# Two loops over items, on five engines, written out as straight code

**Profile.** The page is one execution under the profiler, slowest core; times in us unless marked ns, Lnnn a source line. Parts: engine busy times, 40 slices in busy tenths (PEclk is TensorE's granted clock), DMA queues, the critical chain, the costliest instruction groups (busy, mean ns, idle before and its releaser), DMA issues.

```text
span 1540.6 us, 35504 instructions
## 1 busy us (share of the span) xinstructions
PE 1450.4 (94%) x10944; PEld 1392.1 (90%) x10944; DVE 978.4 (64%) x1440; ACT 1073.1 (70%) x2353; POOL 1072.9 (70%) x953
## 2 busy tenths in 40 slices
PE   4989999999999999999999999989899898999984
PEld 4889999999999999999999999989899898999963
DVE  3556666767666676766767667666566665667562
ACT  3577777777777777777877777767677676767662
POOL 4477776768677676877777777666667666777773
PEclk9999999999999999999999999999999999999997
DMA  6546646655665665576676665645466464654631
GB/s 166 115 101 125 141 106 121 139 108 108 120 137 104 122 138 104 122 155 143 133 128 130 137 139 105 132 94 113 97 107 129 94 117 96 104 132 96 106 64 42
DMA packets 141206, 179.84 MB, mean 117 GB/s; under 512 B 43440, under 2 KB 96816, under 8 KB 141104
## 3 DMA queue, kind: packets, MB, share of 16 engines
q1 hardware_dynamic: 141104, 178.64, 57.9%
HBM read 56.64 MB, written 11.24 MB: 44 GB/s over the span
## 4 chain that ended last, share of the span: by engine, by line
PE 77%; DMA 6%; SPq 5%; DVE 5%; issue 3%; ACT 2%; POOL 1%; DVEq 0%; ACTq 0%; POOLq 0%
PE proj L492 13%; PE proj L494 12%; PE proj L493 12%; PE sc L579 10%; PE pv L594 9%; PE pv L595 9%; PE sc L560 6%; DMA q_stack<-stage_hi 5%; PE sc L561 5%; SPq L403 3%; SPq L401 2%; PE sc L568 1%; DVE row_max L780 1%; DVE y_sb L853 1%; DVE stage_lo L799 1%
## 5 line engine op out<-in xcount | busy, mean ns | idle before, releaser
L905 POOL TENSOR_TENSOR e_lo<-e_ring,e_hi 125x448 fp32r<-125x448 f32 x768 | 906.6, 1196 | 386.9 <-ACT e_ring L712 274.7
L780 DVE TENSOR_REDUCE row_max<-sc 112x1 f32<-112x752 f32 x512 | 481.2, 940 | 387.9 <-PE sc L561 384.4
L709 ACT ACTIVATE e_hi<-sc 125x448 fp32r<-125x448 f32 x768 | 421.6, 549 | 199.4 <-PE sc L579 108.2
L712 ACT ACTIVATE e_ring<-sc 125x448 f32<-125x448 f32 x768 | 424.7, 553 | 0.2 <-POOL e_lo L905 0.2
L594 PE MATMUL pv<-e_hi,v_sb 125*65 125x224 f32 x1536 | 358.7, 269 | 3.3 <-POOL e_lo L905 3.2
L595 PE MATMUL pv<-e_lo,v_sb 125*65 125x224 f32 x1536 | 356.2, 267 | 0.0
L579 PE MATMUL sc<-q_stack,k_stack 128*125 128x224 f32 x1536 | 284.5, 277 | 17.0 <-ACT e_ring L712 16.7
L579 PEld LDWEIGHTS sc<-q_stack,k_stack 128*125 128x125 f32 x1536 | 232.7, 188 | 23.3 <-ACT e_ring L712 21.3
L492 PE MATMUL proj<-w_hi,c_hi 128*125 128x256 f32 x768 | 224.1, 292 | 22.6 <-POOL w_lo L894 14.2
L595 PEld LDWEIGHTS pv<-e_lo,v_sb 125*65 125x65 f32 x1536 | 211.1, 137 | 8.9
L493 PE MATMUL proj<-w_hi,c_lo 128*125 128x256 f32 x768 | 217.7, 284 | 0.0
(11 more groups left out here) (79 smaller groups left out, 2182.9 us busy)
## 6 DMA issues: line engine op xcount, KB each, us to landing
k_stack<-stage_hi SPq DMA_DIRECT2D x256, 187.5 KB, 4.3
k_stack<-stage_lo SPq DMA_DIRECT2D x128, 187.5 KB, 4.9
raw<-in_ctx_t SPq DMA_DIRECT2D x62, 375.0 KB, 3.4
q_stack<-stage_hi SPq DMA_DIRECT2D x256, 56.0 KB, 4.1
pv_wide<-pv_sb SPq DMA_DIRECT2D x128, 112.0 KB, 2.5
raw<-in_w_pieces SPq DMA_DIRECT2D x28, 256.0 KB, 3.0
q_stack<-stage_lo SPq DMA_DIRECT2D x128, 56.0 KB, 4.1
pv_wide<-inverse SPq DMA_DIRECT2D x64, 112.0 KB, 2.5
```

Of the source, the lines that this page charges most:

```text
L709: nc.scalar.activation(e_hi[:, c % 4, :], src, ACT.Exp, scale=SCALE).then_inc(e_hi_act, 1)
L712: nc.scalar.activation(e_ring[0:KEYS, c % 3, :], src, ACT.Exp, scale=SCALE).then_inc(exp_done, 1)
L780: nc.vector.tensor_reduce(row_max[0:QH, j // 2, qt, j % 2:j % 2 + 1], sc[0:QH, 0:2, 0:SPAN], AX.XY, ALU.max).then_inc(max_done, 1)
L905: nc.gpsimd.tensor_tensor(e_lo[:, c % 4, :], e_ring[0:KEYS, c % 3, :], f32(e_hi[:, c % 4, :]), ALU.subtract).then_inc(e_lo_pool, 1)
```

**Timings so far.**

- median of three runs: 1541.76 us
- profiled execution, its own time: 1542.67 us
- its span in the trace: 1540.6 us
- instructions: 35504
- mean granted TensorE clock: 0.983
- PE busy: 1450.4 us (94%), 10944 matmuls
- PE weight load busy: 1392.1 us (90%)
- ACT busy: 1073.1 us (70%)
- POOL busy: 1072.9 us (70%)
- DVE busy: 978.4 us (64%)
- share of PE in the chain that ended last: 77%
- share of "issue" in that chain: 3%
- instruction queues: 102 packets, 1.21 MB

**Computes.**

```python
def layer(query, key_value, Wq, bq, Wk, bk, Wv, bv, Wo, bo, gamma, beta):
    Q = _split_heads(query @ Wq.T + bq)          # (8, 16, 224, 32)
    K = _split_heads(key_value @ Wk.T + bk)      # (8, 16, 750, 32)
    V = _split_heads(key_value @ Wv.T + bv)
    scores = jnp.einsum('bhqd,bhkd->bhqk', Q, K) / np.sqrt(HEAD_DIM)
    attn = jax.nn.softmax(scores, axis=-1)
    ctx = jnp.einsum('bhqk,bhkd->bhqd', attn, V)
    out = ctx.transpose(0, 2, 1, 3).reshape(B, SQ, D) @ Wo.T + bo
    x = query + out
    mu = jnp.mean(x, axis=-1, keepdims=True)
    var = jnp.mean(jnp.square(x - mu), axis=-1, keepdims=True)
    return (x - mu) * jax.lax.rsqrt(var + LN_EPS) * gamma + beta
x = layer(x, ctx_1024, ...)   # layer 0
x = layer(x, ctx_1024, ...)   # layer 1, same keys' source
```

**Patch.** The generator `items` no longer opens loops: it yields the items 0 to 16 one after the other with whole numbers, and so every wait count and every address is a constant. The steps, their order, the tiles and the DMAs stay as they are.

```diff
-    SEGMENTS = [(0, 1), (1, 2), (2, B - 1), (B - 1, B), (B, B + 1), (B + 1, B + 2), (B + 2, ITEMS - 1),
-                (ITEMS - 1, ITEMS), (ITEMS, ITEMS + 1)]
-
-    def items(engine):
+    def items():
 
         pj0, raw0 = 0, len(FIRST) // 2
-        for lo, hi in SEGMENTS:
-            probe = Item(lo, lo, 0, 0)
-            assert probe.n_groups() % 2 == 0 and probe.n_raw() % 2 == 0
-            n_pj, n_raw = probe.n_groups() // 2, probe.n_raw() // 2
-            if hi - lo == 1:
-                yield Item(lo, lo, pj0, raw0)
-            else:
-                with engine.Fori(lo, hi) as i:
-                    yield Item(i, lo, i * n_pj + (pj0 - lo * n_pj), i * n_raw + (raw0 - lo * n_raw))
-            pj0 += n_pj * (hi - lo)
-            raw0 += n_raw * (hi - lo)
+        for i in range(ITEMS + 1):
+            it = Item(i, i, pj0, raw0)
+            assert it.n_groups() % 2 == 0 and it.n_raw() % 2 == 0
+            pj0 += it.n_groups() // 2
+            raw0 += it.n_raw() // 2
+            yield it
...
-            for it in items(sp):
-
-                value = (lambda v: v) if isinstance(it.i, int) else sp.snap
+            for it in items():
+
+                value = int
...
-            for it in items(pe):
+            for it in items():
```

More of the change, by code:

```diff
@@ L731, in _ @@
             act.wait_ge(selectors_loaded, 16 * 2 * GROUP)
-            for it in items(act):
+            for it in items():
                 for g in range(UNITS):
@@ L859, in _ @@
                     split_lo(0, n // 2, kind, m, FIRST_AT[n])
-            for it in items(dve):
+            for it in items():
                 for g in range(UNITS):
@@ L942, in _ @@
             nc.gpsimd.memset(eps[:, :], LN_EPS).then_inc(zeroed, 1)
-            for it in items(pool):
+            for it in items():
                 for g in range(UNITS):
```

**Outcome.** The edit saved 1.3% of the run time.

Written out, the kernel takes 1522.52 us (four runs, 1521.56 to 1526.07) against 1543.24 us for the kernel before in the same comparison; the ratio is 0.9871, with an interval of 0.9837 to 0.9905. That is 20.7 us less.

A forecast was written before the change was run, and what follows sets the result against it. PE was taken to bound the kernel where the change acts. From 1541.8 us, about 24 us lost on PE's path in the second loop were subtracted, with under 1 us from the first, giving 1518 us, range 1510 to 1528.

The forecast's parts named there:

- The cause it named: Second loop's four jumps back: ScalarE's next-round code not there, so it stands 3.7 us and PE loses 3.6 us and more.
- The size of the second loop: Items 10 to 14: five items fall from 471.8 us to 445 to 450 us, so 22 to 27 us go.
- The clock: Second loop: PE's granted clock, 0.98 over a 96.00 us stretch, falls for a while around each ScalarE stand.
- writing out the other loops: First loop: PE busy 89.44 of 90.00 us an item, so loop end and register counts give back under 1 us.
- The way to slower: Ten formerly looped items each stand once for code, 5.5 us each; adds 33 us, giving 1575 us; slower had chance 0.05.

**Why the prediction was nearly right, and where it missed.**

**The cause it named was the cause.** It held that ScalarE stood still, with nothing to wait for, at each jump back of the second loop because its code was not there, and that PE lost time behind it. That is the main cause of the measured gain of 20.7 us. ScalarE's second loop, 305 instructions, lay over four 8 KB blocks of code by the distances of the packets, and in every round five packets of code were fetched and ScalarE stood twice, 1.94 and 3.69 us around the jump traced; the item with the jump took 95.5 us where 89 to 90 is PE's own time. Four kernels show it. With both loops kept and ScalarE's code only shifted by 40 idle instructions, the kernel took 1513.05 us against 1541.06 and the stands were gone, with twenty packets of code fewer. With the shift chosen so that the first loop lay badly and the second well, the time was 1541.11 us, the first loop's five items took 476.4 us in place of 450.0, and the second's 446.7 in place of 471.8. With ScalarE alone written out it took 1515.19 us. With every engine but ScalarE written out it took 1550.29 us and kept all four pairs of stands. Two things the prediction didn't see. It named one stand a jump, of 3.7 us, where there are two, 5.6 us together. And four is also the number of jumps of the first loop, so what placed the loss in the second was the time of its items, and not the count. Why one loop stood and its twin did not it left open; the place in the code is the answer.

The two loops' jumps differ in the trace of the kernel before. At each of the second loop's four, 305 instructions back, a packet of code starts 3 instructions behind the jump, and ScalarE stands, 1.94 and 3.69 us at the one traced. The first loop's jumps, 309 instructions back, bring no packet at all and no stand.

**The size of the second loop was right, a little low.** The sum brought the second loop's items down to the first loop's and took 22 to 27 us off, 24 in the middle. The stretch of five items gave 21.5 us in the kernel after, but 25.3 us when the stands alone were taken away by the shift. The whole kernel fell by 28 us with the shift.

**The clock was read rightly.** The prediction let the granted clock fall for a while behind each stand. In the kernel before it stood at 0.50 of full speed four times in the second loop, for 3.4 to 6.8 us, each time from within or just behind ScalarE's second stand. With the shift it did so not once in that loop, and where the first loop was the badly placed one it did so four times there. Of the 25.3 us that the shift took off the five items, 7.5 are PE's busy time on the same matmuls (451.20 to 443.74 us), which is the clock, and 17.8 are PE's idle time.

**The step that missed: writing out the other loops was put at nothing.** The prediction said that the first loop would give back under 1 us, since its end costs nothing, and its sum had no term for a cost of straight code there. That the loop cost nothing is right; that straight code costs nothing is not. The first loop's five items went from 449.97 to 455.40 us. The second loop's took 446.51 us in the kernel with the shift and 450.28 us written out. Whether ScalarE is written out or not, the straight code of the four other engines costs 7 us (1515.19 against 1522.52) to 9 us (1541.06 against 1550.29). Most of it is PE's: with ScalarE and PE written out 1520.94 us, with all but PE 1514.73 us. PE's two loops ran with no packet of code; straight, PE brings 90 packets of 16 KB in place of 45 or 46. In the kernels with PE written out, PE waits 13.5 to 15.1 us for the copies into the query stack, in the others 7.8 to 9.2 us. In the items of the two former loops its wait for VectorE's low parts grew as well, from 2.5 to 6.3 us. The likely way is that code packets hold up some of the copies' packets: copies that met one took 4.4 us in the mean and the others 3.9. But no run here took the packets away and left the straight code, so that link is argued, not shown, and what lengthened the wait for VectorE stays open. A hint was there beforehand: items 7 to 9, straight code in the kernel before, took 275.78 us, or 91.9 each, where the first loop's took 90.0, though the change from one layer to the next lies in them too.

The two errors had opposite signs: the gain was 2 to 4 us larger than thought and the cost 7 us larger than nothing. So 1518 us was forecast and 1522.5 measured. That they offset each other is luck: with the cost left out, as the prediction had it, the time would have been 1513 to 1515 us, as in the kernels without PE's straight code, 3 to 5 us under the forecast.

**The way to slower did not come.** It put one stand of 5.5 us on each item written out. ScalarE's straight code shows none: the code queue that it shares with VectorE, GpSimd and SyncE brings 65 packets in the run, in the loops' items too, and nowhere in the trace after does ScalarE stand without a releaser.

**What to carry to other kernels.**

When one of two like loops is slower per round, look for an engine that stands without a releaser just behind the jump, and for packets in the instruction queues inside the loop; here the slow loop brought five a round and its twin none. The cure need not be to write loops out: here 40 idle instructions ahead of the loop, on one engine, gave 28 us, and writing out everything gave 21, as PE's straight code took some 6 us back. Write out only the engine that stands, or move its loop to where it lies over fewer blocks, and check the place again after every edit ahead of the loop.

**What the runs showed of the hardware.**

- ScalarE's loops of 309 and 305 instructions ran with no fetch where they lay over three 8 KB blocks (by the distances of the packets). Over four, both fetched five packets of 8 KB a round and stood twice behind the jump: 1.94 and 3.69 us, 5.6 us together, at the one traced in the second loop, and up to 2.0 and 3.8 us in the first.
- PE's loops ran with no fetch as well: no packet in its code queue from 264 to 641 us and from 989 to 1391 us in the kernel before.
- A loop's cost hangs on its place: moving the first loop by 93 instructions in the same code made its four items with a jump 96.2 to 97.1 us long in place of about 90.
- GpSimd's subtraction of 125x448 was slower in straight code: in the kernel before 1187 ns in the mean of items 2 to 6, in its loop, and 1229 ns in items 7 to 9, outside it; in the kernel after 1235 ns in items 2 to 6. Over the whole run it took 1196 to 1203 ns where GpSimd keeps its loops and 1217 to 1232 where it doesn't. The cause is open. The kernel with 1232 ns was the faster of two, 1514.73 against 1520.94 us.
